# The 257th key's part of an attention output: from dense products on TensorE to spread weights, a scaled read and an addition

**Profiler page.** How to read it: one execution, slowest core, us unless ns; L and a number is a source line. 1 busy time by engine, 2 the same in 40 slices (tenths; PEclk the granted TensorE clock), 3 DMA queues, 4 the chain that set the end, 5 groups by cost and what they waited for, 6 DMA issues and landing times.

```text
span 1191.0 us, 35107 instructions
## 1 busy us (share of the span) xinstructions
PE 1128.8 (95%) x13192; PEld 942.5 (79%) x13192; DVE 816.2 (69%) x2833; ACT 721.2 (61%) x2241; POOL 532.9 (45%) x712
## 2 busy tenths in 40 slices
PE   5998999998999999999999999999999999999887
PEld 3677878777788887888888788888888788887676
DVE  2757877678685876868677676867867577676653
ACT  2972665864667757566765656767565665836442
POOL 4696243456254554634445353454634344252220
PEclk9998999999999999999999999999999899999897
DMA  9520000010000000100000010000000000000000
GB/s 286 192 52 20 1 2 6 22 36 23 4 22 22 22 22 4 38 4 22 22 22 22 2 26 18 22 22 19 23 3 4 2 4 2 2 4 2 4 3 4
DMA packets 17731, 30.73 MB, mean 26 GB/s; under 512 B 2200, under 2 KB 14752, under 8 KB 16928
## 3 DMA queue, kind: packets, MB, share of 16 engines
q1 hardware_dynamic: 15264, 27.45, 7.7%
q10 hardware_dynamic: 2304, 1.05, 0.3%
HBM read 27.44 MB, written 1.05 MB: 24 GB/s over the span
## 4 chain that ended last, share of the span: by engine, by line
PE 70%; DVE 15%; POOL 6%; issue 4%; ACT 3%; DMA 1%; SPq 0%; DVEq 0%; POOLq 0%
PE bank L971 15%; PE bank L979 12%; PE bank L855 9%; PE bank L848 6%; PE bank L867 5%; PE bank L937 4%; PE bank L822 3%; PE bank L815 3%; DVE xs L1305 3%; PE bank L881 2%; PE bank L956 2%; POOL rstd L710 2%; DVE xn L1151 1%; DVE P L1295 1%; POOL vtb L790 1%
## 5 line engine op out<-in xcount | busy, mean ns | idle before, releaser
L971 PE MATMUL bank<-xnT,w 128*128 128x128 f32 x2048 | 258.2, 281 | 0.2 <-DVE P L1288 0.2
L971 PEld LDWEIGHTS bank<-xnT,w 128*128 128x128 f32 x2048 | 243.5, 195 | 9.7 <-issue 7.4
L1030 ACT COPY PT<-bank 128x512 f32<-128x512 f32 x256 | 148.8, 587 | 26.2 <-PE bank L855 24.5
L855 PE MATMUL bank<-cst,P 128*128 128x128 f32 x1024 | 156.0, 282 | 5.0 <-ACT P L1022 4.6
L1022 ACT ACTIVATE P<-bank,nmax 128x257 f32<-128x257 f32 x256 | 121.1, 488 | 40.8 <-DVE nmax L1166 39.7
L855 PEld LDWEIGHTS bank<-cst,P 128*128 128x128 f32 x1024 | 116.3, 143 | 31.3 <-issue 22.6
L1162 DVE CUSTOM_DVE_ANT_0 P<-bank,maskb,mscale 128x257 f32<-128x257 f32 x256 | 113.8, 480 | 39.0 <-PE bank L848 38.4
L979 PE MATMUL bank<-w2b,P 128*128 128x128 f32 x1024 | 135.0, 285 | 0.6 <-ACT P L1022 0.6
L1019 ACT ACTIVATE P<-P,nmax 128x257 f32<-128x257 f32 x256 | 130.9, 513 | 6.4 <-DVE nmax L1162 6.2
L979 PEld LDWEIGHTS bank<-w2b,P 128*128 128x128 f32 x1024 | 126.4, 200 | 4.2 <-issue 1.5
L1166 DVE TENSOR_REDUCE nmax<-bank 128x1 f32<-128x257 f32 x256 | 95.4, 414 | 38.3 <-PE bank L848 38.1
(11 more groups left out here) (135 smaller groups left out, 2263.1 us busy)
## 6 DMA issues: line engine op xcount, KB each, us to landing
ctxT<-ctx_in SPq DMA_DIRECT2D x16, 522.0 KB, 3.6
maskb<-mask_in SPq DMA_DIRECT2D x64, 128.5 KB, 2.9
w<-w_in SPq DMA_DIRECT2D x2, 2048.0 KB, 18.7
w2b<-w2b_in SPq DMA_DIRECT2D x1, 2048.0 KB, 26.4
wsq<-wsq_in SPq DMA_DIRECT2D x1, 1224.0 KB
xin<-x_in SPq DMA_DIRECT2D x16, 64.0 KB, 2.6
w2a<-w2a_in SPq DMA_DIRECT2D x1, 1024.0 KB, 17.4
out<-xs ACTq DMA_DIRECT2D x16, 64.0 KB, 1.5
```

Source lines behind the costliest of these rows:

```text
L855: ins = nc.tensor.transpose(ps[:, k * 128:k * 128 + 128], P[s][:, 2 * m + k // 2, (k % 2) * 128:(k % 2) * 128 + 128], ident)
L971: ins = nc.tensor.matmul(ps[:, k * 128:k * 128 + 128], wt[:, m, k * 128:k * 128 + 128], xnT[s][:, :], start=True, stop=True)
L1030: nc.scalar.copy(PT[:, place, m % 2 * 512:m % 2 * 512 + 512], ps[:, :]).then_inc(pt_done[s], 1)
```

**Starting point.**

| what | value |
|---|---|
| median of 3 runs | 1186.34 us (1184.51 to 1186.34) |
| the profiled execution's own time | 1192.6 us |
| its span, first to last instruction | 1191.0 us |
| mean granted TensorE clock | 0.974 |
| read from HBM, written | 27.44 MB, 1.05 MB |

**Task.**

```python
q = _split_heads(Q @ Wq.T + bq)        # 16 heads of 8 features
k = _split_heads(K @ Wk.T + bk)
v = _split_heads(V @ Wv.T + bv)
scores = jnp.einsum('bhqd,bhkd->bhqk', q, k) * NORM
scores = scores + jnp.where(mask == 0, jnp.float32(-1000000000.0), scores)
attn = jax.nn.softmax(scores, axis=-1)              # over 257 keys
ctx = jnp.einsum('bhqk,bhkd->bhqd', attn, v)
return ctx.transpose(0, 2, 1, 3).reshape(b, s, D_MODEL) @ Wo.T + bo
```

**Change tried.** The tail's part of the output is a weight of one exp per row times a value of one per feature, so it needs no sum. In the new version:

- `kvtail` projects the tail's value with four columns only (the new L829, as L828 does for the key). DVE copies it to vt, 4 columns. POOL's part and vtb, vtl go, and so does the constant `tail_block` (512 columns). The context is loaded without the 16 repeated columns.
- `tailT` goes. `tailV` now begins on POOL, which copies column 256 of P's 16 blocks, each value spread over 32 columns, to `tails` (128 x 512). PE transposes these in four pieces into a bank of their own. ACT reads that bank four times, once per sequence, scaled by vt, and writes to On. DVE adds the bank of `pv` to On; the bank of `pv` is then free.
- `rT` has no ACT part any more: `norm` multiplies On with rT's bank directly, which is held until then.
- The costs of these steps, the priorities and EAGER, REACH and LAG are new, and a list WHEN adds a number to the priority of each of the 16 tiles.

```diff
-               ("tril", 32), ("causal1", 32), ("order8", 128), ("order4", 32), ("tail_block", 512),
+               ("tril", 32), ("causal1", 32), ("order8", 128), ("order4", 32),
...
-        "vproj": ((PE, 4 * MM), (VACT, .47)), "kvtail": ((PE, .65), (DVE, .42), (POOL, 1.25)),
+        "vproj": ((PE, 4 * MM), (VACT, .47)), "kvtail": ((PE, .3), (DVE, .3)),
...
-        "tailT": ((PE, TR), (VACT, .2)), "tailV": ((PE, 4 * MM),),
-        "sel": ((DVE, .17), (POOL, 1.02)), "rT": ((PE, 4 * TR + .05), (VACT, .47)),
+        "tailV": ((POOL, 1.02), (PE, 4 * TR + .05), (VACT, .85), (DVE, .65)),
+        "sel": ((DVE, .17), (POOL, 1.02)), "rT": ((PE, 4 * TR + .05),),
...
-EAGER, REACH, LAG = 0.0181, 0.000, 33.80
+EAGER, REACH, LAG = 0.0741, 0.033, 35.97
...
+WHEN = [2.03, -16.39, -45.1, 1.59, 0.35, 7.18, 18.21, 4.91,
+        12.2, 1.24, 2.17, -6.85, 20.12, -29.01, 59.29, 90.3]
...
+                elif kind == "tailV":
+
+                    pool.wait_ge(exp_done[s], at(i, l, U, U))
+                    nc.gpsimd.tensor_copy(tails[s][:, :, :], P[s][:, :, KM].unsqueeze(2).broadcast_to((128, U, 32))
+                                          ).then_inc(tails_done[s], 1)
...
-                    nc.tensor.matmul(ps[0:U, 16:16 + 128], ctxT[s][:, t + GB:t + GB + U], w(f"v{l}"),
-                                     start=True, stop=True).then_inc(full, 1)
+                    nc.tensor.matmul(ps[:, 4:8], w(f"v{l}"), ctxT[s][:, t:t + GB], start=True,
+                                     stop=True).then_inc(full, 1)
...
                 elif kind == "tailV":
-                    pe.wait_ge(tail_done[s], at(i, l, 1, 1))
-                    pe.wait_ge(vtail_done[s], at(i, l, 1, 1))
-                    ps = bank[bank_of[("pv", s, l, 0), i, 0]]
+
+                    pe.wait_ge(tails_done[s], at(i, l, 1, 1))
                     for b in range(GB):
-                        ins = nc.tensor.matmul(ps[:, 128 * b:128 * b + 128],
-                                               vtb[s][:, 128 * b:128 * b + 128], tT[s][:, :], start=False,
-                                               stop=(b == GB - 1), skip_group_check=True)
-                    ins.then_inc(attn_done[s], 1)
+                        ins = nc.tensor.transpose(ps[:, 128 * b:128 * b + 128],
+                                                  tails[s][:, NGR * b:NGR * b + NGR, :], ident)
+                    ins.then_inc(full, 1)
...
-                elif kind == "rT":
-                    wait_full(act, i, step)
-                    nc.scalar.copy(On[s][:, :, :, :].rearrange("p j b s -> p b j s"),
-                                   ps[:, :].rearrange("p (b j s) -> p b j s", b=GB, j=J)).then_inc(rT_done[s], 1)
+                    act.wait_ge(kvtail_done[s], at(i, l, 2, 2))
+                    for b in range(GB):
+                        ins = nc.scalar.activation(
+                            On[s][:, :, b, :], ps[:, 128 * b:128 * b + 128].rearrange("p (j s) -> p j s", j=J),
+                            ACT.Copy, scale=vt[s][:, l, b:b + 1])
+                    ins.then_inc(tail_done[s], 1)
...
+                elif kind == "tailV":
+
+                    dve.wait_ge(tail_done[s], at(i, l, 1, 1))
+                    dve.wait_ge(pv_done[s], at(i, l, GB, GB))
+                    sums_on = On[s][:, :, :, :].rearrange("p j b s -> p b j s")
+                    ps = bank[bank_of[("pv", s, l, 0), i, 0]]
+                    nc.vector.tensor_tensor(sums_on, ps[:, :].rearrange("p (b j s) -> p b j s", b=GB, j=J), sums_on,
+                                            ALU.add).then_inc(on_done[s], 1)
```

More of the change, by code:

```diff
@@ L150, in group_tasks @@
             add("pv", l, b, ("ptrans", l, 2 * b + 1, VACT), *([] if b else [("vproj", l, 1, VACT)]))
-        add("tailT", l, 0, ("soft", l, U - 1, VACT))
-        add("tailV", l, 0, ("tailT", l, 0, VACT), ("pv", l, GB - 1, PE), ("kvtail", l, 0, POOL))
+        add("tailV", l, 0, ("soft", l, U - 1, VACT), act=[("kvtail", l, 0, DVE)], dve=[("pv", l, GB - 1, PE)])
         if l == 0:
@@ L157, in group_tasks @@
                 add("vproj", 1, m, ("pv", 0, GB - 1, PE))
-            add("kvtail", 1, 0, ("tailV", 0, 0, PE), ("scores", 0, GB - 1, PE))
+            add("kvtail", 1, 0, ("scores", 0, GB - 1, PE))
         add("sel", l, 0, ("soft", l, U - 1, VACT))
@@ L176, in group_tasks @@
                 add("spv", l, 0, ("sptrans", l, 0, VACT), ("vself", l, 0, VACT))
-            add("norm", l, m, *([("spv", l, 0, PE)] if m else [("rT", l, 0, VACT), ("tailV", l, 0, PE)]))
+            add("norm", l, m, *([("spv", l, 0, PE)] if m else [("rT", l, 0, PE), ("tailV", l, 0, DVE)]))
             add("oproj", l, m, ("norm", l, m, POOL), dve=[("xpb", l, m, POOL)])
@@ L197, in group_tasks @@
         ("vproj", 0, 0, PE): [("pv", 1, GB - 1, PE)],
-        ("kvtail", 0, 0, PE): [("tailV", 1, 0, PE), ("scores", 1, GB - 1, PE), ("kvtail", 1, 0, POOL)],
+        ("kvtail", 0, 0, PE): [("scores", 1, GB - 1, PE)],
         ("ln", 0, 0, DVE): [("lnT", 1, 2, DVE), ("lnT", 0, 0, DVE), ("xpb", 0, 0, POOL)],
@@ L327, in problem @@
                 frees[q], frees_k[q] = number[s, ("scores", l, m // NGR, PE), i], m % NGR
[L328 to L331, removed]
+        elif kind == "norm" and e == DVE:
+            frees[q] = number[s, ("spv" if m else "rT", l, 0, PE), i]
+        elif kind in FILLS and e == {"route": VACT, "tailV": VACT, "up": step_parts("up", l, m)[-1][0]}.get(kind, [
+                x for x, _ in step_parts(kind, l, m)[1:] if x in (DVE, VACT)][0] if kind not in ("scores", "pv", "spv", "rT") else 9):
             frees[q] = number[s, (kind, l, m, PE), i]
+        elif kind == "tailV" and e == DVE:
+            frees[q] = number[s, ("pv", l, 0, PE), i]
         elif kind == "lnT" and e == VACT:
@@ L387, in build_order @@
     return orders, banks, place_of, [(what, g) for _, g, what in sorted(loads)]
-EAGER, REACH, LAG = 0.0181, 0.000, 33.80
[L391 to L422, removed]
-         ("vproj", 0, PE): -124.57, ("vproj", 0, VACT): 151.71, ("vproj", 1, PE): 10.87, ("vproj", 1, VACT): 7.85,
-         ("vself", 0, PE): 1.96, ("vself", 0, VACT): 2.42, ("vself", 1, PE): -12.83, ("vself", 1, VACT): -711.36,
-         ("wT", 1, PE): -6.82, ("wT", 1, VACT): 3.77, ("wb2", 1, PE): -23.57, ("wb2", 1, DVE): -240.75,
-         ("xpb", 0, POOL): -38.45, ("xpb", 1, POOL): -354.88}
@@ L1382 @@
     tail = cx[:, :, KM, :].transpose(0, 2, 1)
-    ctx = np.concatenate([cx[:, :, :KM, :].transpose(0, 3, 1, 2).reshape(NG, D, GB * KM), tail,
-                          np.repeat(tail, NGR, axis=2)], 2)
+    ctx = np.concatenate([cx[:, :, :KM, :].transpose(0, 3, 1, 2).reshape(NG, D, GB * KM), tail], 2)
     arrays = {
```

82 lines of the change are left out of this document (52 added, 30 removed).

**Forecast.** PE, busy 68.81 of 70 us, was taken to bound the middle. Terms -28.8 (PE), -0.9 (loads), +1.8 (last tile) and -8 (end) sum to -35.9: 1156.7 from 1192.6, 1150 us for the median, range 1132 to 1180.

**Effect.** Run time went down by 1.6%.

The changed kernel takes 1167.91 us (median of 4 runs, 1165.98 to 1169.71); the kernel before took 1185.75 us beside it. The ratio is 0.9842, 95% interval 0.982 to 0.9864: 18 us less, 1.6%. The forecast was 1150, the range 1132 to 1180. The total lies in the range, but outside the forecast's own 1143 to 1163. PE's term promised too much, DVE's was not nothing, and the program's end gave more than was counted.

What follows compares the result with a forecast made beforehand.

Steps and rivals of the forecast that it cites:

- the forecast's own 1143 to 1163: Whole kernel: band around the forecast time of 1150 us, inside the wider range, given a chance of 0.54.
- PE's term: Tail and kvtail: 0.90 us less PE work in each pass, all of it coming off the time, -28.8 us.
- PE has room: Rival, whole kernel: waits between engines set the time, so less PE work changes nothing, 1186 us; chance 0.06.
- The DVE term: Tail: the new 128x512 addition gives DVE 0.69 us more a pass, off PE's path, so no time cost.
- The end: After the last L875: a third tile's feed-forward steps fill PE's idle time, -8 us, bounds 0 and -12.7.
- The loads' -0.9 us: Start of the program: the constants lose 512 columns, 262 KB, ahead of everything else: -0.9 us, or 0.
- The +1.8 us of the last tile: Last tile: the longer way from the last exp to the weighted sum, covered by no other stream, adds 1.8 us.
- The longer way decides: Rival, middle steps: each stream sets the pace, 1.2 us more a step, PE's freed time idles, 1205 us; chance 0.10.
- Only PE's part of the chain shrinks: Rival, whole kernel: 70% of 28.8 us comes off, nothing gained at the end, 1167 us; chance 0.15.
- The clock rival: Rival, every tile: transposes replacing products bring a clock fall to 0.50 in each tile, +25 us, 1175 us; chance 0.07.
- Steps of about 68 us: Middle: sign that the forecast is right, a tile taking about 68 us, against 69.83 before.
- The text's own test for a wrong forecast: Middle: the forecast is wrong if PE's idle time grows by more than the 1.8 us a tile it was relieved of.

Runs made afterwards that it cites:

- a_pe_thrice: Changed kernel at its own order, PE makes the tail's four transposes three times, 28 us more PE time in all: 1185.96 us, ratio 0.9993 to the kernel before.
- b_one_product: Kernel before at its own order, tailV makes one of its four dense products, PE loses 21.5 us in all: 1179.29 us, ratio 0.9927.
- a_act_one: Changed kernel at its own order, ACT reads the tail's bank once, 512 wide, instead of four times: 1169.45 us, ratio 0.984 to the kernel before.

**Why the prediction was right in the total and wrong in its parts.**

**The step that failed** is "Since PE is busy for 68.8 of 70 us there, I let all of it come off the time: -28.8 us". The prices behind it were near: transposes 0.43 for 0.44 at best, `kvtail` 0.24 less where 0.15 was taken, and PE's busy time fell by 30 us. But 28 us of PE time are worth 18 at the new order (a_pe_thrice), and at the old one 21.5 are worth 8.7 (b_one_product), so 40 to 65%. In the old order a part of the rest is seen as waits for POOL's sum over the heads, 3.0 to 7.5 us in the middle. A possible reason besides, which no run isolates, is that spans of matmuls overlap the next start, by 0.16 us for the four of L855 (0.60 against 0.44); waits shorter than that would read as busy time. The rival "PE has room" was the one that spoke of this, and got too small a chance: it was right as a mechanism and too strong as a size. The Trainium skill ("Perfetto Trace Analysis", Identifying the Most-Contended Engine) calls the matmuls' busy time a bad measure of how close a kernel is to its limit. Here the runs agree with it: the weight loads were busy for 404 of 490 us in the old middle, 83%, and a good part of PE's time didn't count. The reason that the section gives, that pipelined instructions look smaller in the trace, is another than the one above.

**The DVE term** was "off PE's path", worth nothing. Doubling the addition cost 12.1 us, and taking 58% of it away brought 5.6. Carried on in proportion, the addition costs some 10 us of what PE gave. This is an extrapolation, since the kernel can't do without it, and by the intervals it means anything from 3 to 16 us.

**The end** was given -8 us with -12.7 as bound, for what stands behind the last tail: from L875 at 1140.00 before, and from the transposes L876 at 1113.30 now. These stretches, before and now:

```profile
1140.00:1191.00 51.00, 41.48 (x406) 38.75 (x404) 25.31 (x90) 13.98 (x46) 8.08 (x13) 0.87 0.01 4
1113.30:1168.00 54.70, 51.56 (x542) 49.26 (x538) 36.13 (x124) 19.72 (x66) 12.33 (x19) 1.00 0.02 5
```

The second holds 14 expert steps more, as the term had it, 12.7 us of PE work by its price, and is 3.7 us longer: a gain of 9 us, near the term. PE idles for 3.1 us there instead of 9.5, so the mechanism, a third tile's steps filling the last tile's waits, is seen. But the term left out the clock, 0.87 before and 1.00 now, and no run tells its share from that of the waits. The profiles' -23 us from 1035 us on hold more than this term: PE's idle time fell by 9.8 us and its busy time by 13.2, with 48 instructions less and a clock of 0.99 where it was 0.90. At equal PE time the end was 18.5 us shorter than before (a_pe_thrice against before), up to 7.5 of it the executions'.

**ACT, POOL, loads.** ACT's four reads took the 1.14 us and cost nothing that could be measured (a_act_one). POOL's copy was shorter than its bound, and the way from the last exp to the sum is 0.4 us shorter for it than was counted. The loads' -0.9 us is not seen: PE's first product starts at 10.11 us before and at 12.08 in the change, and between 9.5 and 12.3 us in all the runs, with either size of the constants. The +1.8 us of the last tile no run isolates.

**The rivals.** "The longer way decides" (1205) fell as a total, but part of its mechanism may be in the middle: a tile takes 490 / 6.98 = 70.2 us before and 70.7 now, with less PE work in it. It was to decide from 1.8 us more idle PE a step, and 1.1 show. Its sign was to be PE's waits for the output projection and the layer norm's transpose. In the middle these fell, from 3.0 and 2.9 us to 2.4 and 1.5; the new waits stand in the self-attention and the experts. "Only PE's part of the chain shrinks" (1167) met the total within 1 us, but by accident: it let 70% of PE's time count and gave nothing to the end; the two traces show the gain behind 1035 us and none before. The clock rival fell, and the clock went the other way: the falls at 598.8 and 670.4 us of before are gone in the change. With 32 x 4 transposes in place of products the middle's clock is 1.00, and it stayed at 0.99 up to the cut with 28 us more of them in a_pe_thrice. The rule of the Trainium skill ("TensorE: Matmul & The Clock Gate", Part 4: PE-mode transpose) that a transpose doesn't count as a busy PE in the way that a product does shows no effect here, in an order that has products around its transposes.

Of what would show it right, the prices came, and a last stretch with less idle PE came. "Steps of about 68 us" and "PE busy for over 97%" in the middle did not: 6.93 tiles in 490 us are 70.7 us a tile, and PE is busy for 474 of 490 us, 96.7%. The text's own test for a wrong forecast, idle time of PE growing by more than 1.8 us a tile, was half met: 7.8 us more in seven tiles show as idle, 1.1 each. Where the rest went in the middle is shown only in part, by the two new waits, 6.8 us together; beyond that the runs show that PE's and DVE's time each count for about half.

**What to carry to other kernels.**

In a kernel that four engines share under a fixed order, the busiest engine's time counts in part and so does the next one's: here 40 to 65% for PE and about half for DVE, with wide intervals, though one was busy for 95% and the other for 69%. Price an operation by doubling it at the fixed order before believing that it is hidden. Compare two programs by the time at which each has done the same share of its work: that shows in one row each whether a gain comes from the steady part or from the end. Compare the clock of the two as well: here a part of the gain went with it.

**What was not expected of the hardware.**

A POOL copy that spreads 16 values over 512 columns takes 615 ns, where a product with a second, fixed operand of that size takes 1042 (L735). An ACT copy of 128x512 from PSUM takes 582 ns (L1036), the same read with a scale from a tile 693.
